# A perceiver layer on one core: other order of work at the beginning (products of ones, uncleared key rows, weights first, queries one group later, tables in parts)

**Trace summary.** The page is one execution under the profiler, slowest core; times in us unless marked ns, Lnnn a source line. Parts: engine busy times, 40 slices in busy tenths (PEclk is TensorE's granted clock), DMA queues, the critical chain, the costliest instruction groups (busy, mean ns, idle before and its releaser), DMA issues.

```text
span 321.6 us, 6591 instructions
## 1 busy us (share of the span) xinstructions
PE 280.8 (87%) x2199; PEld 231.9 (72%) x2199; DVE 186.2 (58%) x509; ACT 161.3 (50%) x346; POOL 138.6 (43%) x172
## 2 busy tenths in 40 slices
PE   1988999999964998888979789888688999999995
PEld 0576878787752796777967666765465999999993
DVE  2549577777789799999967454763568000000001
ACT  1154588888887797897989702110113221111220
POOL 1955777877785475666557713500231000000000
PEclk9999799999997799999999979997999999999999
DMA  7923144433329601706217099500000043000000
GB/s 209 330 83 108 51 115 130 116 101 113 82 58 368 246 3 30 249 3 198 83 45 234 2 305 409 219 0 0 0 2 0 2 145 119 0 2 0 2 0 33
DMA packets 27745, 33.72 MB, mean 105 GB/s; under 512 B 2180, under 2 KB 24324, under 8 KB 27588
## 3 DMA queue, kind: packets, MB, share of 16 engines
q1 hardware_dynamic: 26112, 30.68, 29.5%
q10 hardware_dynamic: 1608, 2.71, 2.7%
HBM read 31.38 MB, written 0.26 MB: 98 GB/s over the span
## 4 chain that ended last, share of the span: by engine, by line
PE 44%; DVE 24%; issue 6%; POOL 6%; ACT 4%; DVEq 1%; POOLq 0%; ACTq 0%
PE bank L1180 26%; DVE S L843 4%; PE bank L1315 3%; PE bank L1327 3%; DVE S L948 3%; PE bank L1316 3%; PE bank L1264 2%; POOL S L424 2%; POOL S L419 2%; PE bank L1329 1%; PE bank L1529 1%; DVE small L832 1%; ACT S L631 1%; DVE S L960 1%; POOL R L430 1%
## 5 line engine op out<-in xcount | busy, mean ns | idle before, releaser
L1180 PE MATMUL bank<-S 96*128 96x256 f32 (+4 forms) x376 | 87.6, 387 | 5.1 <-DVE S L997 1.9
L1180 PEld LDWEIGHTS bank<-S 96*128 96x128 f32 (+2 forms) x376 | 68.5, 189 | 20.3 <-ACT S L514 4.5
L631 ACT ACTIVATE S<-bank 128x512 f16<-128x512 f32 (+1 forms) x136 | 68.5, 621 | 10.7 <-PE bank L1316 10.4
L462 POOL TENSOR_TENSOR S<-S 128x256 f16<-128x256 f32 x68 | 51.8, 762 | 29.2 <-ACT S L631 18.5
L843 DVE TENSOR_REDUCE S<-bank 128x2 f32<-128x512 f32 (+1 forms) x68 | 46.2, 683 | 1.5 <-PE bank L1264 1.0
L1147 DVE TENSOR_TENSOR S<-bank,S 128x256 f16<-128x256 f32 x9 | 3.8, 424 | 62.9 <-ACT S L687 37.5
L948 DVE TENSOR_TENSOR S<-S 128x256 f16<-128x256 f32 x68 | 32.1, 475 | 8.5 <-PE bank L1329 4.3
L1315 PE MATMUL bank<-S,R 128*128 128x256 f16 x136 | 34.6, 280 | 1.7 <-ACT S L631 1.1
L1316 PE MATMUL bank<-S,R 128*128 128x256 f16 x136 | 34.2, 278 | 0.0
L1327 PE MATMUL bank<-R,S 128*128 128x129 f16 x272 | 32.5, 221 | 1.2 <-POOL S L462 0.9
L1180 PE MATMUL bank<-R,S 128*128 128x256 f32 x144 | 32.6, 380 | 0.0
(11 more groups left out here) (187 smaller groups left out, 443.9 us busy)
## 6 DMA issues: line engine op xcount, KB each, us to landing
R<-in_wo_dram SPq DMA_DIRECT2D x9, 1024.0 KB, 8.3
R<-in_wi_dram SPq DMA_DIRECT2D x5, 1024.0 KB, 13.4
wi_res<-in_wi_dram SPq DMA_DIRECT2D x4, 1024.0 KB, 8.7
S<-in_ctx_dram SPq DMA_DIRECT2D x16, 192.0 KB, 2.8
S<-in_ctxT_dram SPq DMA_DIRECT2D x16, 192.0 KB, 2.8
R<-R SPq DMA_DIRECT2D x13, 128.0 KB
rowv<-in_rows_dram ACTq DMA_DIRECT2D x1, 1280.5 KB, 9.8
S<-in_gates_dram SPq DMA_DIRECT2D x1, 768.0 KB, 4.5
```

Of the source, the lines that this page charges most:

```text
L462: pool.tensor_tensor(p_lo[:, s, 0:T], prob[:, s, 0:T], p_hi[:, s, 0:T], ALU.subtract).then_inc(sem("plo0_done"), 1)
L631: ins = act.activation(dst[:, s], bank[s % 2], ACT.Exp, scale=1.0 / (RANGE * RANGE))
L1180: ins = pe.matmul(dst, lhsT[k], rhs[k], start=k == 0, stop=k == n - 1)
```

**Timings so far.**

| | before |
|---|---|
| median of 3 runs | 326.02 us |
| span of the profiled execution | 321.6 us |
| PE busy | 280.8 us (87%) |
| PE weight load busy | 231.9 us (72%) |
| DVE busy | 186.2 us (58%) |
| ACT busy | 161.3 us (50%) |
| POOL busy | 138.6 us (43%) |
| DMA, stretch from 6.5 to 10.3 us | 353 GB/s |
| DMA, stretch from 10.3 to 13.5 us | 368 GB/s |
| tables loaded at the start: rows and constants | 1280.5 + 640.0 KB |
| granted PE clock, stretch from 33 to 36 us | 0.60 |
| first product of group 6 starts | 44.16 us |
| first softmax exponential starts | 106.65 us |

**Computes.**

```python
xn = layernorm(x, ln_x_g, ln_x_b)            # context, 4096 x 192
ln = layernorm(latents, ln_l_g, ln_l_b)      # latents, 256 x 256
q = ln @ Wq.T
kv = jnp.concatenate([xn @ Wkv.T, ln @ Wlkv.T], axis=1)   # 4352 rows, 256 for keys and 256 for values
qn = rmsnorm(q, qn_g) * SCALE                # per head, 4 heads of 64
kn = rmsnorm(k, kn_g)
attn = jnp.einsum('bhid,bhjd->bhij', qn, kn) # masked, softmax, times v, then Wo
```

**Change tried.**

- PE multiplies ones by ones 34 times before its first real product, as soon as a tile of ones is set.
- The rows 66 to 127 of keys and queries are not cleared; the products that use them read 66 rows instead of 128. The clearing on POOL is gone.
- DVE scales the weights, takes the statistics of context group 0, takes the mean off the weights, and only then does the layernorm of the latents. The two halves of the weights come on two queues, the small table of gamma and beta first.
- The bias product before group 0 is made for the keys' half only; the values' half is made after the last group's product.
- The turn of the latents stays behind group 0; projection and norm of the queries move behind group 1, their split behind DVE's step 3, their turn behind PE's step 4, their store behind DVE's step 5. PE still waits for that store after its step 5.
- The tables of later stages (rows, constants, columns) are loaded in parts behind the reloads of the context groups, on SP's queue; so are the latents' weights `wl`, the row of ones and the mask rows.
- Some semaphores are shared (renames, left out below).

```diff
 LATE = 4
+WARM = 34
 LAG = 3
...
 NLEV = 7
+TABLE_CUTS = 4
+TABLES = 16 * (TABLE_CUTS + 4)
...
-            sp.dma_start(wc_raw, v(wkvT, "(k p) n -> p k n", k=2)).then_inc(sem("wc_in"), 16)
-            sp.dma_start(colc, cols_ctx).then_inc(sem("wc_in"), 16)
+            def tables(n):
+                if n < TABLE_CUTS:
+                    at, to = (early + (NROW - early) * i // TABLE_CUTS for i in (n, n + 1))
+                    sp.dma_start(rowv[:, at:to], rows[at:to].partition_broadcast(P)).then_inc(sem("tables_in"), 16)
+                elif n == TABLE_CUTS:
+                    sp.dma_start(cst[:, C_TRI:], consts[:, C_TRI:]).then_inc(sem("tables_in"), 16)
+                elif n == TABLE_CUTS + 1:
+                    sp.dma_start(colv[:], cols).then_inc(sem("tables_in"), 16)
+                    sp.dma_start(gt_sb[:], v(gateT, "(k p) n -> p k n", p=P)).then_inc(sem("tables_in"), 16)
+                    sp.dma_start(lrw_sb[:], lrw).then_inc(sem("tables_in"), 16)
+            early = ROW["bo"][0]
+            sp.dma_start(colc, cols_ctx).then_inc(sem("colc_in"), 16)
+            sp.dma_start(wc_raw[:, 0], wkvT[0:CT]).then_inc(sem("wc_in0"), 16)
             load_ctx(0, 0)
             load_ctx(1, 1)
-            sp.dma_start(wq, v(wqT, "(k p) n -> p k n", k=2)).then_inc(sem("latent_weights_in"), 16)
-            sp.dma_start(wl, v(wlkvT, "(k p) n -> p k n", k=2)).then_inc(sem("latent_weights_in"), 16)
-            for g in range(4):
+            sp.dma_start(wq, v(wqT, "(k p) n -> p k n", k=2)).then_inc(sem("wq_in"), 16)
+            for g in range(NCP - 2):
                 reload(g, g % 2)
-            with sp.Fori(2, NCP // 2 - 1) as it:
-                for s in range(2):
-                    reload(2 * it + s, s)
-                    copy_high(2 * it + s - 4)
+                if g == 0:
+                    sp.dma_start(keyA[DH:DH + 1], key_ones).then_inc(sem("keyA_in"), 16)
+                    sp.wait_ge(sem("mask16_done"), 1)
+                    for h in range(HEADS):
+                        sp.dma_start(keyA[DH + 1:KR, h, :], mask16).then_inc(sem("mrow_in"), 16)
+                if g == 1:
+                    sp.dma_start(wl, v(wlkvT, "(k p) n -> p k n", k=2)).then_inc(sem("latent_weights_in"), 16)
+                if g >= 2:
+                    tables(g - 2)
+                if g >= 4:
+                    copy_high(g - 4)
             for g in range(NCP - 6, NPAIR - LATE):
...
             sp.wait_ge(sem("kv_mm"), NPAIR)
+            sp.wait_ge(sem("bw_mm"), 2)
             sp.dma_start(gw, v(gates, "(k p) n -> p k n", p=P)).then_inc(sem("delta_weights_in"), 16)
...
         def _(pool):
+            pool.memset(ones16[:], 1.0).then_inc(sem("ones16_set"), 1)
             pool.memset(mhalf[:], -0.5)
...
             pool.memset(ones[:], 1.0)
-            pool.memset(ones16[:], 1.0)
             pool.memset(cmean, 1.0 / DC)
...
-            pool.memset(qT_max, 0.0)
-            pool.memset(qT_exp, 0.0)
-            pool.memset(per_head_room[:, :, 0:NKEY // 2], 0.0).then_inc(sem("rows_clear"), 1)
-            pool.wait_ge(sem("lat_done"), H2)
-            pool.wait_ge(sem("tables_in"), 80)
+            pool.wait_ge(sem("rows0_in"), 16)
             pool.tensor_tensor(gqk, row("qn_g"), row("kn_g"), ALU.mult).then_inc(sem("pool_link"), 1)
-            pool.wait_ge(sem("qr_ready"), 1)
-            pool.tensor_tensor(heads8(qn), heads8(qf), per_head(qr), ALU.mult).then_inc(sem("pool_link"), 1)
-            pool.wait_ge(sem("pool_link"), 2)
-            pool.tensor_tensor(heads8(qn), heads8(qn), gqk.unsqueeze(1).to_broadcast([P, 2 * HEADS, DH]), ALU.mult
-                               ).then_inc(sem("qn_ready"), 1)
+            def scale_queries():
+                pool.wait_ge(sem("qr_ready"), 1)
+                pool.tensor_tensor(heads8(qn), heads8(qf), per_head(qr), ALU.mult).then_inc(sem("pool_link"), 1)
+                pool.wait_ge(sem("pool_link"), 2)
+                pool.tensor_tensor(heads8(qn), heads8(qn), gqk.unsqueeze(1).to_broadcast([P, 2 * HEADS, DH]), ALU.mult
+                                   ).then_inc(sem("qn_ready"), 1)
...
                 pool_step(g, g % 2)
+                if g == 2:
+                    scale_queries()
             with pool.Fori(0, 4) as it:
...
-            pool.tensor_tensor(xbuf[:], xbuf[:], row2("bo"), ALU.add).then_inc(sem("xbo_done"), 1)
+            pool.wait_ge(sem("tables_in"), TABLES)
+            pool.tensor_tensor(xbuf[:], xbuf[:], row2("bo"), ALU.add).then_inc(sem("bias_added"), 1)
...
             early = ROW["bo"][0]
+            act.dma_start(wc_raw[:, 1], wkvT[CT:2 * CT]).then_inc(sem("wc_in1"), 16)
             act.dma_start(xbuf[:], v(x[0], "(h p) c -> p h c", p=P)).then_inc(sem("x_in"), 16)
...
             act.dma_start(mask8, v(mask, "o (p n) -> (o p) n", n=P)).then_inc(sem("mask_in"), 16)
-            act.dma_start(rowv[:, early:], rows[early:].partition_broadcast(P)).then_inc(sem("tables_in"), 16)
-            act.dma_start(cst[:, C_TRI:], consts[:, C_TRI:]).then_inc(sem("tables_in"), 16)
-            act.dma_start(colv[:], cols).then_inc(sem("tables_in"), 16)
-            act.dma_start(gt_sb[:], v(gateT, "(k p) n -> p k n", p=P)).then_inc(sem("tables_in"), 16)
-            act.dma_start(lrw_sb[:], lrw).then_inc(sem("tables_in"), 16)
             nc.scalar.preload_act_table(ACT.Sqrt)
...
             deviation(0, 0)
-            evac(bw, bank[6][:, 0:512], "bw_mm", 1, "bw_done")
+            evac(bw[:, 0:C], bank[6][:, 0:C], "bw_mm", 1, "bw_done")
             evac(v(lnT, "p a b -> p (a b)"), bank[5], "lnT_mm", 1, "lnT_done")
...
                 act_step(g, g % 2)
-                if g == 0:
+                if g == 1:
...
                     act.activation(qsq, bank[4], ACT.Square).then_inc(sem("q_sq"), 1)
-                    act.activation(qf, bank[4], ACT.Copy)
+                    act.activation(qf, bank[4], ACT.Copy).then_inc(sem("q_sq"), 1)
                     act.wait_ge(sem("q_ss"), 1)
                     act.activation(qsd, qss, ACT.Sqrt, scale=1.0 / DH).then_inc(sem("q_sd"), 1)
-                if g == 1:
-                    act.wait_ge(sem("rows_clear"), 1)
-                    act.dma_start(keyA[DH:DH + 1], key_ones).then_inc(sem("keyA_in"), 16)
-                    act.wait_ge(sem("mask16_done"), 1)
-                    for h in range(HEADS):
-                        act.dma_start(keyA[DH + 1:KR, h, :], mask16).then_inc(sem("mrow_in"), 16)
             with act.Fori(0, 4) as it:
...
             square(last, 0)
+            evac(bw[:, C:2 * C], bank[1][:, 0:C], "bw_mm", 2, "bw_done")
             key_norm(last, 0)
...
             dve.wait_ge(sem("pool_consts"), 1)
-            dve.wait_ge(sem("wc_in"), 32)
-            for k in range(2):
-                ins = dve.tensor_scalar(wc[:, k], wc_raw[:, k], colc[:, k:k + 1], None, ALU.mult)
-            link(ins, "wg_done")
+            dve.wait_ge(sem("colc_in"), 16)
             for k in range(2):
...
             link(ins, "bfree_done")
-            dve.wait_ge(sem("x_in"), 16)
-            dve.wait_ge(sem("rows0_in"), 16)
-            norm(xbuf, lat, R_LAT, "ln_l_g", "ln_l_b", "lat_done", twice=True)
-            dve.wait_ge(sem("cmean_mm"), 1)
             for k in range(2):
-                ins = dve.tensor_tensor(wc[:, k], wc[:, k], bank[7][0:CT, 0:512], ALU.subtract)
-            link(ins, "wprep_done")
+                dve.wait_ge(sem(f"wc_in{k}"), 16)
+                ins = dve.tensor_scalar(wc[:, k], wc_raw[:, k], colc[:, k:k + 1], None, ALU.mult)
+            link(ins, "wg_done")
+            def less_mean():
+                dve.wait_ge(sem("cmean_mm"), 1)
+                for k in range(2):
+                    ins = dve.tensor_tensor(wc[:, k], wc[:, k], bank[7][0:CT, 0:512], ALU.subtract)
+                link(ins, "wprep_done")
+            def latents():
+                dve.wait_ge(sem("x_in"), 16)
+                dve.wait_ge(sem("rows0_in"), 16)
+                norm(xbuf, lat, R_LAT, "ln_l_g", "ln_l_b", "lat_done", twice=True)
...
                 dve.wait_ge(sem("qT_mm"), 1)
-                dve.wait_ge(sem("rows_clear"), 1)
                 link(dve.tensor_copy(v(qT_max[0:KR], "p h t -> p (h t)"), bank[6].bitcast(F16)[0:KR, :]))
...
                 dve.wait_ge(sem("vlo_done"), g - 1)
+                dve.wait_ge(sem("bw_done"), 2)
                 for t in range(2):
...
             ctx_aggr(0, 0)
+            less_mean()
             ctx_rstd(0, 0)
+            latents()
             dve.wait_ge(sem("bw_done"), 1)
...
                 if g == 0:
-                    q_norms()
...
                 if g == 1:
+                    q_norms()
+                if g == 3:
                     q_split()
-                if g == 4:
+                if g == 5:
                     q_store()
...
+            pe.wait_ge(sem("ones16_set"), 1)
+            for _ in range(WARM):
+                pe.matmul(bank[5][:, 0:P], ones16[:], ones16[:], start=True, stop=True)
```

(84 more changed lines are left out.)

**Forecast.** It took group 0's start and PE's time from there to group 6 as the bound: 4.3 us gained less 2.1 us given back makes 2.2 us less, 323.8 us, range 320.0 to 326.2 us.

**Outcome.** The edit cost 4.4% of the run time.

The changed kernel takes 338.94 us (median of 4 runs, 337.56 to 340.81); the kernel before took 325.3 us (4 runs, 323.78 to 326.63). The ratio is 1.044, 95% interval 1.0375 to 1.0505: 13.6 us slower. One run of the last kernel of the experiments (340.80 us, more than 1.5% above the fastest of its four) counts as a slow run and is in neither the median nor the ratio given there.

What follows compares the result with a forecast made beforehand.

Steps and rivals of the forecast that it cites:

- Group 0 was to start at 9.0 us: Start on PE: warmed PE, half the bias product and 1.9 MB of tables moved away start group 0 4.3 us earlier.
- The products of ones were to warm PE up: Before group 0 on PE: the mean and bias products, 3.73 and 3.40 us before, no longer run at half pace.
- From the start of group 0 to that of group 6 it was to take 33 us: PE from group 0 to group 6: 33 us instead of 30.9 us, so 2.1 us of the gain given back.
- The wait for the store of the queries: PE before group 6: idle some 4 us, as the store now follows DVE's step 5.
- The wait before the turn of the queries: PE before the turn of the queries: 1 to 2 us more idle time.
- the sum: Whole kernel: 4.3 us gained ahead of group 0 less 2.1 us given back makes 2.2 us less, 323.8 us.
- the strongest way to slower: Group 0 gains only 2 us, idle time lowers the clock to 0.60, groups take over a microsecond more each: about 327 us.
- What PE gains or loses by group 6 was to reach the end: From 45 us on PE is the limit (34.41 of 35 us busy), so PE's gain by group 6 reaches the end.
- the extra bias product in idle time: End of the keys on PE: one more product of about 0.9 us, expected to fall into idle time.

Runs made afterwards that it cites:

- the last kernel of the experiments: The kernel before with the changed queries' order and products of 66 rows, the rest of the change left out: 339.66 us, ratio 1.0437.
- three other kernels with the same start: The changed kernel with the queries' order put back (331.29 us), the queries' store one step earlier (331.71 us), or products of ones in three idle stretches (330.86 us).

**Why the prediction was wrong.**

The prediction was 323.8 us, a small gain, with a chance of 0.07 for slower by over 1%; the kernel took 338.9 us, 13.6 us more than before. The main cause is that the queries are handled one group later: that order alone, in the kernel before, took 336.2 us, 10.5 us more (ratio 1.0304). PE works in a fixed order, and the turn of the queries and then group 6 now stand behind work of DVE that is done late; PE stands still for 3.5 and 4.1 us, and after each wait its products run at half pace for up to a whole group.

- **Group 0 was to start at 9.0 us, 4.3 us earlier, as the tables no longer stand in the way of its data: wrong.** It starts at 13.40 us, 0.1 us later. The context data landed at 11.3 us instead of 12.4 us: in the first 10 us the loads moved 192 GB/s instead of 240 GB/s. Taking the mean off the weights (12.10 to 13.35 us) now stands behind the statistics that wait for that data. Why the loads ran slower was not tried.
- **The products of ones were to warm PE up: not in the changed kernel's trace, and without use elsewhere.** There the mean product still takes 3.73 us, as before the change; in three other kernels with the same start it takes 1.96 us. In none of them did it help group 0, as PE stood still for 3 us or more between: group 0 took 7.04 us in the changed kernel, 6.61 and 6.51 us in two of the others, and 3.72 us only in the third, where that gap was filled with more products of ones.
- **From the start of group 0 to that of group 6 it was to take 33 us: wrong, 41.0 us** (54.42 - 13.40), against 30.9 us before. The wait for the store of the queries was forecast as some 4 us, for the reason that the trace shows (the store's turn on DVE comes only after group 5's product), and is 4.14 us. The wait before the turn of the queries was put at 1 to 2 us and is 3.5 us: the split takes 5.2 us on DVE (37.9 to 43.1 us) instead of 3.7 us before (26.8 to 30.5 us), in a stretch where POOL is busy for 4.2 of 4.7 us; whether POOL is the reason was not tried. What was to be saved in between was saved in part: waits of 0.82, 2.12 and 0.23 us are gone and waits of 1.20 and 0.63 us have come, and group 4 takes 3.72 us instead of 4.80 us.
- **The step that failed most: the sum added the idle time alone and put what follows it at nothing.** Group 0 took 7.04 us, group 5 4.95 us and group 6 7.01 us, where 3.6 to 3.7 us are full pace: 8.1 us together. With the same order and PE fed products of ones in the gaps, the kernel took 330.9 us, 8.1 us less. The prediction had this mechanism, but only as the strongest way to slower, with "over a microsecond more each" and 327 us in all; it is 3.4 us for a whole group at half pace, and it came with waits that the sum had itself forecast.
- **That the products read 66 rows instead of 128 stood nowhere in the sum: wrong.** Alone in the kernel before it took 327.05 us against 324.48 us, 2.6 us more. The products are not shorter (273 ns each in both), and at the start of the attention the clock came back for good at 116.8 us instead of 108.5 us.
- **What PE gains or loses by group 6 was to reach the end, with the extra bias product in idle time: right.** Group 6 starts 10.3 us late and runs 3.3 us slower, and the group after it starts 13.4 us late. From the last group's product to the load of the exponential's table it is 13.68 us before (88.47 to 102.15) and after (101.39 to 115.07).

In sum: 10.5 us for the queries and 2.6 us for the rows, each measured alone, make 13.1 of 13.6 us; both together without the rest gave a ratio of 1.0437, the whole change 1.0440. The rest of the new start is not free of cost in itself. With the queries' order put back and all else of the change kept, the kernel took 331.3 us against 325.7 us before; its group 0 is slow (6.61 us) and its group 6 2.6 us late. In the changed kernel this is covered: its group 6 starts at 54.42 us, and at 54.56 us in the kernel with the queries' order alone, whose group 0 is fast (3.62 us) but whose group 5 takes 7.02 us instead of 4.95 us. So the parts do not simply add.

**What to carry to other kernels.**

When a change makes PE wait, add to the wait the price of the products behind it at half clock: here a wait of 4.1 us cost 7.5 us (4.14 us idle and 3.4 us in group 6). Look at each engine's fixed order for the instruction that PE will wait for next, and move that one forward: with the store of the queries one step earlier the changed kernel took 331.7 us, 7.2 us less. If a wait can't be avoided, cheap products in the gap keep the clock (8.1 us less here, with three gaps filled). Products at the very start are lost if PE stands still again before the real work.

**What was not expected of the hardware.**

- Changing only the rows that a product reads moved the time at which the clock came back. With 66 instead of 128 rows in the products with `keyA`, behind the same waits at the end of the keys (1.7 and 2.9 us), the score products came to full pace at 116.8 us instead of 108.5 us (with 128 rows the clock had also been back for some 3 us from 102 us on), while their length at full pace was the same (273 ns). In five traces of kernels with 66 rows the time from the load of the exponential's table to the end is 222.6 to 224.1 us, in the two with 128 rows it is 219.5 and 219.6 us.
- The granted clock of the first 10 us reads 1.00 while products run at half pace (3.73 us for four of 512 columns, against 1.96 us in the kernels where the products of ones had taken effect), so the pace of the products themselves is the surer sign at the start of a trace.
- The Trainium skill, "TensorE: Matmul & The Clock Gate", section "HAM oscillation — how this bites in real kernels", tells of PE losing its clock at each wait for data and starting the next tile slowly. The traces agree, here with waits for DVE of 3.0 to 4.6 us and groups of 4.7 to 7.0 us behind them instead of 3.6 us. Behind shorter waits they show both: a group of 4.80 us after 2.12 us of waiting in the kernel before, and one of 3.67 us after 2.21 us in the same kernel with 66 rows.
